# Two fused layers on one core: selection casts, position net steps and three shift products placed elsewhere

### What does this kernel compute?

```python
# x: (32, 32, 128), g = cond_64: (32, 64)
x = x + ffn0(cond0(x, g))       # layer 0
x = x + ffn1(cond1(x, mask))    # layer 1

# cond0: 8 experts, top 2, and a shared one
scores = softmax((x @ wt.T + repeat(g @ wg.T)) / 2)
# ffn0: 16 experts in 4 groups, top 2 groups, top 4 experts, and a shared one
y = sum_e combine[e] * (silu(x @ w_gate[e]) * (x @ w_up[e])) @ w_down[e] + shared

# cond1: attention, 16 heads of 64, one key/value head, relative position bias
h = silu(ln(pos @ w0 + b0, g0))           # the "position net", 63 rows x 128
h = silu(ln(h @ w1 + b1, g1))
bias = (h @ w2 + b2)[i - j + 31]
out = ln(softmax(8 * l2norm(q) @ l2norm(k).T + bias) @ v @ Wout, g_out)

# ffn1: 8 experts, top 2
h = layernorm(x)[:, :, None, :] * ln_g + ln_b
y = gelu(h @ W1 + b1) @ W2 + b2 + x       # ln_b @ W1 becomes part of the bias
```

### What was edited?

It has three parts. At the start, the two casts that fill `gate_sel` go to before VectorE's wait for the turned input, and the three small operations for `seq_tile`, `seq_slot` and `slot_rows` go to behind the first half's low part; `first_low(1)` goes from before unit 0 to behind unit 1. In layer 0's experts, the second norm's statistics of the position net go behind unit 5 instead of unit 4, `rp_norm(1)` behind unit 9 instead of unit 7, and the Silu, the turn, the copy, the last matmul and the last addition of the position net each two or three units later. In the attention, `shift_bias(6)` goes ahead of `values(0)`, so that three sets stand there and one behind.

```diff
                         gate_rows_high(1, s, F_EXP)
                 if u in (2 * C_BLK + 12, 2 * C_BLK + 14):
                     high_w1((u - 2 * C_BLK - 12) // 2)
-                if u == 2 * C_BLK + 8:
+                if u == 2 * C_BLK + 11:
                     act.wait_ge(v_rp, 5)
                     act.activation(rp_h[:, 1, :], rp_h[:, 0, :], ACT.Silu).then_inc(act_rp, 1)
 
...
                     pe.wait_ge(v_rp, 3)
                     pe.matmul(bank(7)[0:POSN, 320:448], rp_T[:, 0, :], rp_w1[:, :], start=True, stop=True)\
                         .then_inc(pe_rp, 1)
-                if j == 9:
+                if j == 11:
                     rel_turn(2)
-                if j == 12:
+                if j == 14:
                     pe.wait_ge(v_rp, 6)
                     pe.matmul(bank(7)[0:HEADS, 320:320 + POSN], rp_w2[:, :], rp_T[:, 1, :], start=True, stop=True)\
                         .then_inc(pe_rp, 1)
...
                 if t == 0:
                     shift_bias(4)
                     shift_bias(5)
+                    shift_bias(6)
                 values(t)
                 if t == 0:
-                    shift_bias(6)
                     shift_bias(7)
                 if t >= 1:
                     project(t - 1)
...
             dve.memset(gate_rows_r[:, :].bitcast(f32), 0.0)
             link(dve.memset(gate_sel[:, :, :].bitcast(f32), 0.0))
             dve.wait_ge(ready, 1)
-            dve.tensor_reduce(seq_tile[:, :], ident[0:SEQ, 0:SEQ].rearrange("p (t q) -> p t q", q=BPT), AX, ALU.add)
-            link(dve.tensor_reduce(seq_slot[:, :], ident[0:SEQ, 0:SEQ].rearrange("p (t q) -> p q t", q=BPT), AX,
-                                   ALU.add))
-            dve.tensor_copy(slot_rows[:, :].rearrange("p (q i) -> p q i", i=LEN),
-                            seq_slot[:, :].unsqueeze(2).broadcast_to([SEQ, BPT, LEN]))
+            for g in (0, LOW_ROW):
+                dve.tensor_copy(gate_sel[g:g + F_EXP, :, :].rearrange("p q (h m) -> p (q h) m", h=2),
+                                ident[g:g + F_EXP, g:g + F_EXP].unsqueeze(2).broadcast_to([F_EXP, F_EXP, DH]))\
+                    .then_inc(v_sel, 1)
+
             def first_low(s):
                 cols = slice(s * HW, (s + 1) * HW)
                 dve.wait_ge(v_T, s + 1)
...
             dve.wait_ge(pe_xT, 2)
             turned(1, bank(5), 0, lo=False)
             first_low(0)
+            dve.tensor_reduce(seq_tile[:, :], ident[0:SEQ, 0:SEQ].rearrange("p (t q) -> p t q", q=BPT), AX, ALU.add)
+            link(dve.tensor_reduce(seq_slot[:, :], ident[0:SEQ, 0:SEQ].rearrange("p (t q) -> p q t", q=BPT), AX,
+                                   ALU.add))
+            link(dve.tensor_copy(slot_rows[:, :].rearrange("p (q i) -> p q i", i=LEN),
+                                 seq_slot[:, :].unsqueeze(2).broadcast_to([SEQ, BPT, LEN])))
             dve.wait_ge(pe_cond, 1)
             dve.tensor_tensor(cond_rows[:, :].rearrange("p (t e) -> p t e", e=C_EXP),
                               bank(7)[0:SEQ, 128:128 + C_EXP].unsqueeze(1).broadcast_to([SEQ, TILES, C_EXP]),
                               seq_tile[:, :].unsqueeze(2).broadcast_to([SEQ, TILES, C_EXP]), ALU.mult)\
                 .then_inc(v_small, 1)
-            for g in (0, LOW_ROW):
-                dve.tensor_copy(gate_sel[g:g + F_EXP, :, :].rearrange("p q (h m) -> p (q h) m", h=2),
-                                ident[g:g + F_EXP, g:g + F_EXP].unsqueeze(2).broadcast_to([F_EXP, F_EXP, DH]))\
-                    .then_inc(v_sel, 1)
-
             def c_unit(u):
 
                 s, b = divmod(u, C_BLK)
...
             link(dve.tensor_tensor(z, z, bank(7)[:, 192:256].rearrange("p (t e) -> p t e", e=8), ALU.add))
             link(dve.tensor_reduce(r_sum[:, :], z, AX, ALU.max))
             dve.tensor_tensor(z, z, bc(r_sum[:, :]), ALU.subtract).then_inc(v_z, 1)
-            first_low(1)
             c_unit(0)
             dve.wait_ge(act_exp, 1)
             link(dve.tensor_reduce(r_sum[:, :], e8, AX, ALU.add))
...
             link(dve.tensor_tensor(e8, e8, bc(r_inv[:, :]), ALU.mult))
             dve.wait_ge(ready, 5)
             c_unit(1)
+            first_low(1)
             link(dve.tensor_tensor(big, e8.unsqueeze(2).broadcast_to([P, TILES, 8, 8]),
                                    e8.unsqueeze(3).broadcast_to([P, TILES, 8, 8]), ALU.subtract))
             c_unit(2)
...
                                    mb.unsqueeze(3).broadcast_to([P, TILES, 4, 4]), ALU.mult))
 
             for t in range(TILES):
-                dve.max(r_max[:, t, :], r_z[:, t, :])
+                ins = dve.max(r_max[:, t, :], r_z[:, t, :])
+            link(ins)
             f_unit(4)
-            dve.wait_ge(pe_rp, 2)
-            link(dve.tensor_tensor(rp_h[:, 0, :], bank(7)[0:POSN, 320:448], rp_rows[:, 3, :], ALU.add))
-            link(dve.bn_stats(rp_st[:, :], rp_h[:, 0, :]))
-            dve.bn_aggr(rp_mv[:, 1, :], rp_st[:, :]).then_inc(v_rp, 1)
             link(dve.memset(r_max[:, :, F_TOPK:8], MARK))
             for t in range(TILES):
                 ins = dve.match_replace(r_m[:, t, :], r_max[:, t, :], r_z[:, t, :], MARK)
             link(ins)
             f_unit(5)
+            dve.wait_ge(pe_rp, 2)
+            link(dve.tensor_tensor(rp_h[:, 0, :], bank(7)[0:POSN, 320:448], rp_rows[:, 3, :], ALU.add))
+            link(dve.bn_stats(rp_st[:, :], rp_h[:, 0, :]))
+            dve.bn_aggr(rp_mv[:, 1, :], rp_st[:, :]).then_inc(v_rp, 1)
             f_unit(6)
             link(dve.scalar_tensor_tensor(r_z[:, :, :], r_m[:, :, :], MARK, r_z[:, :, :], ALU.is_equal, ALU.mult))
             link(dve.tensor_reduce(r_sum[:, :], r_z[:, :, :], AX, ALU.add))
...
                 dve.tensor_tensor(bias1[:, c], bank(6)[:, c], vec[:, V_B1 + c.start:V_B1 + c.stop], ALU.add)\
                     .then_inc(v_b1, 1)
 
-            rp_norm(1)
             dve.wait_ge(ld["att"], 176)
             for u in range(8, 16):
                 f_unit(u)
+                if u == 9:
+                    rp_norm(1)
                 if u == 9:
                     link(dve.tensor_tensor(s_dup[:, :], qk_scale[:, 0, :], qk_scale[:, 1, :], ALU.mult))
                     link(dve.tensor_scalar(s_dup[:, :], s_dup[:, :], ATT_SCALE, None, ALU.mult))
...
                     link(dve.tensor_scalar(mask_add[:, :, :], mask_u8[:, :, :], 1.0, -MASKED, ALU.subtract, ALU.mult))
                 if u >= 12:
                     weigh(1, u - 12, f_hid, F_PAIRS, F_BLK)
-                if u == 10:
+                if u == 12:
                     dve.wait_ge(pe_rp, 3)
                     dve.tensor_copy(rp_T[:, 1, :], bank(7)[:, 256:256 + POSN]).then_inc(v_rp, 1)
-                if u == 13:
+                if u == 15:
                     dve.wait_ge(pe_rp, 4)
                     dve.tensor_scalar(rp_out[:, :], bank(7)[0:HEADS, 320:320 + POSN], rp_b2[:, 0:1], None, ALU.add)\
                         .then_inc(v_rp, 2)
```

### What did one profiled run look like?

How to read it: one execution, slowest core, us unless ns; L and a number is a source line. 1 busy time by engine, 2 the same in 40 slices (tenths; PEclk the granted TensorE clock), 3 DMA queues, 4 the chain that set the end, 5 groups by cost and what they waited for, 6 DMA issues and landing times.

```text
span 266.9 us, 5111 instructions
## 1 busy us (share of the span) xinstructions
PE 247.8 (93%) x1848; PEld 198.0 (74%) x1848; DVE 214.8 (80%) x423; ACT 147.5 (55%) x239; POOL 106.1 (40%) x145
## 2 busy tenths in 40 slices
PE   7898999889999969978999998989899999999994
PEld 5675557667899949967767766768688888888884
DVE  5997768987876497886559987889998888788883
ACT  2655524336631455788235455387687767877550
POOL 2799410133592746844337676533140101101000
PEclk9999999999999999999689999999999999999999
DMA  6994430010300002201300000007192000000002
GB/s 169 236 275 55 140 138 0 1 42 0 52 2 0 2 5 79 75 6 31 92 2 4 2 4 0 2 4 234 37 306 95 0 0 2 1 0 0 2 0 81
DMA packets 25178, 14.54 MB, mean 54 GB/s; under 512 B 11969, under 2 KB 21862, under 8 KB 25153
## 3 DMA queue, kind: packets, MB, share of 16 engines
q1 hardware_dynamic: 24608, 13.92, 19.1%
q0 software_dynamic: 544, 0.29, 0.9%
HBM read 13.58 MB, written 0.62 MB: 53 GB/s over the span
## 4 chain that ended last, share of the span: by engine, by line
PE 58%; DVE 22%; POOL 9%; issue 4%; ACT 3%; DMA 2%; SPq 1%; DVEq 0%; POOLq 0%; ACTq 0%
PE ps L924 13%; PE ps L925 12%; PE ps L926 12%; PE ps L1082 5%; PE ps L1021 3%; POOL w_lo L503 3%; PE ps L1048 3%; PE ps L985 2%; DMA w_stage<-in_L_cond_w_up 2%; DVE arena L1671 2%; DVE arena L1689 1%; DVE g_lo L1761 1%; PE ps L1137 1%; DVE ssum L1664 1%; DVE arena L1654 1%
## 5 line engine op out<-in xcount | busy, mean ns | idle before, releaser
L924 PE MATMUL ps<-act_hi,w_hi 128*128 128x512 f32 x120 | 48.3, 403 | 3.6 <-DVE arena L1394 2.2
L865 ACT ACTIVATE att_bias<-ps,bias 128x512 f32<-128x512 f32 x64 | 43.5, 689 | 13.2 <-PE ps L926 11.3
L925 PE MATMUL ps<-act_lo,w_hi 128*128 128x512 f32 x120 | 47.1, 393 | 0.0
L926 PE MATMUL ps<-act_hi,w_lo 128*128 128x512 f32 x120 | 47.0, 392 | 0.0
L1761 DVE TENSOR_TENSOR g_lo<-att_bias,g_hi 128x1024 fp32r<-128x1024 f32 x32 | 39.9, 1258 | 0.7
L924 PEld LDWEIGHTS ps<-act_hi,w_hi 128*128 128x128 f32 x120 | 22.5, 188 | 10.1 <-issue 5.2
L926 PEld LDWEIGHTS ps<-act_hi,w_lo 128*128 128x128 f32 x120 | 22.6, 188 | 5.0
L925 PEld LDWEIGHTS ps<-act_lo,w_hi 128*128 128x128 f32 x120 | 22.6, 188 | 4.5
L1757 DVE CAST g_hi<-att_bias 128x1024 fp32r<-128x1024 f32 x16 | 12.4, 774 | 8.6 <-ACT att_bias L865 8.6
L704 ACT ACTIVATE xc<-ps 128x512 f32<-128x512 f32 x18 | 10.8, 598 | 14.8 <-PE ps L926 14.8
L1444 DVE TENSOR_TENSOR arena<-arena,ps 128x512 f32<-128x512 f32 x24 | 16.1, 684 | 3.4 <-PE ps L985 3.3
(11 more groups left out here) (281 smaller groups left out, 581.4 us busy)
## 6 DMA issues: line engine op xcount, KB each, us to landing
arena<-gate_m SPq DMA_DIRECT2D x16, 256.0 KB, 4.7
w_stage<-in_L_ffn_W SPq DMA_DIRECT2D x9, 256.0 KB, 2.8
w_stage<-in_L_ffn_W SPq DMA_DIRECT2D x1, 1792.0 KB, 7.9
x_tok<-in_x SPq DMA_DIRECT2D x2, 256.0 KB, 3.3
w_stage<-in_L_ffn_w_gate SPq DMA_DIRECT2D x1, 512.0 KB, 4.7
w_stage<-in_L_ffn_w_up SPq DMA_DIRECT2D x1, 512.0 KB, 6.2
w_stage<-in_L_cond_Wq SPq DMA_DIRECT2D x1, 512.0 KB, 5.6
f_down<-in_L_ffn_w_down SPq DMA_DIRECT2D x1, 512.0 KB, 5.7
```

The costliest lines, as they stand in the source:

```text
L865: act.activation(gelu[:, k % 2, b, :], bank(b), ACT.Gelu, bias=bias1[:, c:c + 1])\
L924: pe.matmul(dst, wh, xh, start=first, stop=False)
L925: pe.matmul(dst, wh, xl, start=False, stop=False)
L926: return pe.matmul(dst, wl, xh, start=False, stop=last)
```

### What were the times without the change?

| what | value |
|---|---|
| time, median of 3 (range) | 266.52 us (265.47 to 266.8) |
| profiled execution: its own time, its span | 268.66 us, 266.9 us |
| TensorE (PE) busy | 247.8 us, 93% of the span |
| VectorE (DVE) busy | 214.8 us, 80% |
| ScalarE (ACT) busy | 147.5 us, 55% |
| GpSimd (POOL) busy | 106.1 us, 40% |
| chain that ended last, by engine | PE 58%, DVE 22%, POOL 9%, issue 4%, ACT 3% |
| granted TensorE clock from 118 to 127 us, from 128.4 to 134 us, from 136 to 140 us | 1.00, 0.50, 1.00 |

### What did the forecast say?

The prediction took TensorE as the engine the end follows, idle in three places for VectorE or ScalarE. Gains of 0.5 + 0.7 + 2.2 = 3.4 us, of 266.5, gave 263.1 us, range 261.6 to 265.3.

### What happened to the run time?

New time over old: 0.994, so faster.

| | before | after |
|---|---|---|
| median of 20 timed executions (range) | 266.56 us (265.19 to 273.65) | 264.57 us (263.73 to 266.55) |
| ratio, 95% interval | | 0.994 (0.9918 to 0.9963) |
| profiled execution: own time, span | 268.66 us, 266.9 us | 264.33 us, 262.5 us |
| mean granted clock of the profiled execution | 0.987 | 0.992 |

The account below looks back on a forecast made before the run.

Parts of the forecast that it names:

- Shift set: Attention, ahead of the first values: a set fits TensorE's 1.32 us gap, clock more likely than not stays 1.00; 2.2 us.
- The best case: Attention: with 0.3 us idle left, the clock stays at 1.00 from about 128.4 us; whole gain there about 3 us.
- Position net: Layer 0's experts: TensorE's waits of 1.00 and 0.76 us go, the Silu costs about 0.4 us again; 0.7 us net.
- Start: At the input: units 0 and 1 about 0.7 us later, unit 2 follows at once; about 0.5 of 1.36 us gained.
- The sum: Whole kernel: 0.5 at the start, 0.7 in layer 0's experts and 2.2 in the attention, 3.4 us of 266.5.
- the way to 268.5 us: Half clock falls later, at denser matmuls, costing some 3 us more; later start not made good. Slower by over 0.5%: 0.04.

### Why the gain was less than half of the forecast

The main cause: the change removes one fall of TensorE's clock and gets another. Moving the one set of shift products is worth about 2.5 us, but in the whole change the clock falls to one half (0.51 from 98 to 100 us, 0.64 from 100 to 102 us) behind an idle stretch in the query stage of the profiled execution; by their mean clocks (0.987 to 0.994) all 20 timed executions lost clock somewhere. With seven products whose results nobody reads put into that stretch, all 6 executions had a mean clock of 0.998 or more, and the kernel went from a ratio of 0.994 (0.9918 to 0.9963) to 0.9872 (0.9822 to 0.9922), 1.8 us of 266.6. Without the fall the change was thus worth 3.4 us by the middle of the interval, the size of the forecast's sum.

Point by point:

- **Shift set, moved ahead of the first values (forecast 2.2 us: 1.0 us of idle time, and the clock more likely than not kept).** Right. With this part alone the ratio was 0.9908, 2.5 us (interval 1.3 to 3.6), and 9 of 12 executions kept a mean clock of 0.997 or more, where no execution with the old order reached it. Two profiled executions in step with each other, one with the old order and one with the new, split the gain into 0.89 us of idle time and 1.53 us of clock. The best case was put at about 3 us; from the first values to the first output products the pair of before and after shows 4.0 us. But the half clock of about 6.8 us in the profile before was longer than usual: that execution took 268.66 us against a median of 266.52, with a mean clock of 0.987, where the commonest value of other executions of the same kernel is 0.994.
- **Position net, its steps put later among layer 0's experts (forecast 0.7 us: both waits gone, 0.4 us back at the new Silu).** Nearly right locally. Unit 7 waits 0.40 us instead of 1.00, but 0.48 us is lost ahead of unit 9, behind the selection steps, so these two cancel. From unit 9's first product to unit 12's first TensorE took 5.62 us instead of 6.37, with 0.18 us for the Silu, less than the 0.4 foretold, and the units behind took 0.13 us more: 0.6 us net. All eight profiles agree: from the first unit of the experts to their first down product it is 31.1 us in the four without this part and 30.5 us in the four with it. In the kernel's time it did not show: with this part alone the ratio was 1.0026 (0.9986 to 1.0066), and 7 of 10 executions had a mean clock of 0.987 or less.
- **Start, with the casts moved ahead of the input (forecast 0.5 us of the 1.36 us).** The trace shows the forecast mechanism: the first units come 0.4 us later (9.74 against 9.36; 0.7 was forecast), unit 2 1.2 us earlier (12.60 against 13.77). But much of such a difference is between executions: with only the shift set moved, and this part not made, a profiled execution waited 0.71 us ahead of unit 2 in place of 1.36, and had the first unit of layer 0's experts at 38.20 us. The other two without this part had it at 40.02 and 40.39 us; of the five with it four had it at 38.25 to 38.66 and one at 40.07. The start part alone measured 0.9995 (0.9948 to 1.0042). How much it gives stays open.
- **The sum (0.5 + 0.7 + 2.2).** This is the step that failed. It added the time won ahead of 96 us as if the stages behind kept their clock because the profile before shows 1.00 there. In the profile after they did not: a lead of 1.94 us at the turn of the second half's tiles was 0.34 us at the next turn of queries, 1.6 us lost to the half clock. (Not all of that lead is the change's: the profile with only the shift set moved came there at 96.42, nearly as early as the 96.24 of the whole change.) With the start and the position net's part alone the ratio was 1.0001 (0.9963 to 1.004), and 10 of 12 executions had a mean clock of 0.987 or less. The forecast named a fall elsewhere only as the way to 268.5 us, at 3 us and with a small chance; a fall came, at about 1.8 us. The median, 264.57 us, lies inside the forecast range of 261.6 to 265.3 us, above its centre of 263.1.

Adding up what was measured: 2.5 us for the shift set and 0.6 us for the position net, less 1.8 us for the new fall, leaves 1.3 us, beside 1.6 us measured. The intervals of the ratios reach 0.6 to 1.3 us to each side, so this sum can't tell a small gain at the start from none.

What stays open is why the fall comes. The same wait of 1.7 us and then 0.85 us, with TensorE busy for about 1.5 of 4 us, stands in every kernel but the one with the stretch filled. The clock stayed at 1.00 behind it in the profiles of before, of the start alone and of the shift set alone, and fell in those of the whole change, of the position net alone, of start with position net, and of start with shift set. An earlier arrival does not decide it: the turn came at 96.42, 96.43 and 98.18 us where the clock stayed, and at 96.24, 96.50, 97.69 and 97.99 where it fell. Nor are the position net's steps needed for it, as the last of the four has them in their old place; but with them left out of the change 5 of 12 executions kept the clock, and with them none of 20, so that they make it more frequent is not excluded. The fall behind the first values is no surer: with start and position net moved and the old order of shift sets, the profile kept its clock at 1.00 behind the same wait of 1.32 us. Filling shows that the idle stretch is needed for the fall, not what decides between two executions that both have it.

The Trainium skill, "TensorE: Matmul & The Clock Gate", Part 1, says that a monitor sets the array's clock gate by how busy the array has lately been, to 2.4 or 1.2 GHz, and that it does not start anew with a kernel, so that runs of one kernel differ. The traces agree with the first: the granted clock read 1.00, and 0.50 throughout each fall (values between are stretches that hold both), it fell behind stretches with 1.3 to 1.7 us of idle time, and in the profiles it did not fall where either was filled. They fit the second for the shift set alone, where 9 of 12 executions kept the clock. For the whole change all 20 lost it, and no run here explains that.

### What carries over to other kernels?

Treat an idle stretch of TensorE ahead of dense products as two costs, the wait and a possible half clock behind it, and expect the second to move: after a change elsewhere it may come behind a gap that was harmless in the profile of before. Compare the profiled execution's own time and mean clock with the median before reading a loss of clock from it, and read the mean clocks of all timed executions, not one trace. Where a gap can't be removed, fill it with useful products (another set moved ahead, 2.5 us here) or with ones that nobody reads (1.8 us here); both were worth more here than shortening the work in front of it (ratio 1.0001 for the other two parts together).

### What did the runs show of the hardware?

- Seven products of 128x512 whose results nobody reads, in a gap of 1.67 us, took a kernel from a ratio of 0.994 to 0.9872, and the mean clock of its profiled execution from 0.992 to 1.00.
- Moving one set of four matmuls (1.0 us) ahead of a wait, with no work saved, was worth 2.5 us (1.3 to 3.6) by the ratio; between two profiles in step it was 2.42 us, of which 1.53 us was clock.
- The two casts of 16x1024 took 2.39 us between 8 and 10.5 us, while GpSimd made low parts, and 1.40 us between 4.1 and 5.5 us, when GpSimd was idle. That GpSimd is the reason was not tried.
- Profiled executions of kernels with the same start were up to 2.2 us apart at the first unit of layer 0's experts (40.02 us before, 40.39 us with only the position net's steps moved, 38.20 us with only the shift set moved).
- The same idle stretch, with the same waits to within 0.02 us, was followed by a fall of the clock in four profiled executions and by none in three; the falls lasted about 3.4 or 6.8 us.
